# One wait for all start-up loads becomes a signal for each load, in a fused cross-attention and mixture-of-experts kernel

**Profiler page.** The page is one execution under the profiler, slowest core; times in us unless marked ns, Lnnn a source line. Parts: engine busy times, 40 slices in busy tenths (PEclk is TensorE's granted clock), DMA queues, the critical chain, the costliest instruction groups (busy, mean ns, idle before and its releaser), DMA issues.

```text
span 914.9 us, 14519 instructions
## 1 busy us (share of the span) xinstructions
PE 801.5 (88%) x4800; PEld 656.7 (72%) x4800; DVE 593.5 (65%) x1691; ACT 571.3 (62%) x890; POOL 538.3 (59%) x622
## 2 busy tenths in 40 slices
PE   1847657999999999999999999999999999889998
PEld 1535435778777777878777877777787877767887
DVE  2469685867676867768586777786777858642221
ACT  1555667676668676767767666867676776633221
POOL 2447586766667584848686666768484858541010
PEclk9977577999999999999999999999999999989999
DMA  8300101020200202020102020110202010101010
GB/s 253 103 8 1 19 12 47 1 73 6 69 3 25 53 12 59 12 64 14 59 1 72 7 70 1 35 43 12 59 13 64 3 59 1 59 1 59 1 58 11
DMA packets 37355, 34.84 MB, mean 38 GB/s; under 512 B 23153, under 2 KB 34078, under 8 KB 35230
## 3 DMA queue, kind: packets, MB, share of 16 engines
q1 hardware_dynamic: 34934, 28.88, 11.3%
q0 software_dynamic: 1248, 4.73, 1.5%
q10 hardware_dynamic: 1096, 0.29, 0.2%
HBM read 28.30 MB, written 4.33 MB: 36 GB/s over the span
## 4 chain that ended last, share of the span: by engine, by line
PE 45%; ACT 22%; issue 15%; DVE 9%; POOL 5%; DMA 3%; ACTq 0%; POOLq 0%; DVEq 0%
PE y_ps L827 18%; PE h_ps L814 11%; ACT signs L533 10%; ACT hid L584 5%; PE m_ps L778 5%; ACT over L535 4%; PE s_ps L769 4%; POOL over L337 3%; DVE fsum L955 3%; PE m_ps L722 3%; DMA sw_all<-sw_scratch 2%; DVE fold_b L961 2%; ACT xn L481 1%; DVE g L1080 1%; PE m_ps L803 1%
## 5 line engine op out<-in xcount | busy, mean ns | idle before, releaser
L337 POOL TENSOR_TENSOR over<-S,tau 128x1232 f32<-128x1232 f32 x128 | 286.6, 2251 | 232.7 <-DVE tau L973 230.1
L827 PE MATMUL y_ps<-w_sb,hid 128*128 128x256 f32 x1152 | 281.5, 388 | 39.9 <-ACT hid L584 30.2
L814 PE MATMUL h_ps<-x1nT,w_sb 128*128 128x256 f32 x1152 | 275.6, 382 | 0.0
L827 PEld LDWEIGHTS y_ps<-w_sb,hid 128*128 128x128 f32 x1152 | 212.8, 191 | 86.1 <-ACT hid L584 57.7
L814 PEld LDWEIGHTS h_ps<-x1nT,w_sb 128*128 128x128 f32 x1152 | 215.2, 191 | 30.4 <-issue 3.0
L955 DVE TENSOR_REDUCE fsum<-over 128x16 f32<-128x1232 f32 x96 | 137.4, 1431 | 40.7 <-ACT over L535 40.6
L535 ACT ACTIVATE over<-over 128x1232 f32<-128x1232 f32 x128 | 155.6, 1228 | 3.0
L584 ACT ACTIVATE hid<-g 128x512 f32<-128x512 f32 x144 | 89.6, 622 | 65.2 <-DVE g L1080 64.7
L1080 DVE SCALAR_TENSOR_TENSOR g<-h_ps,sw_all 128x512 f32<-128x512 f32 x128 | 87.5, 684 | 58.0 <-PE h_ps L814 36.8
L533 ACT ACTIVATE signs<-over 128x1232 bf16<-128x1232 f32 x96 | 117.1, 1220 | 7.4 <-POOL over L337 7.2
L952 DVE TENSOR_TENSOR fold_a<-signs 128x640 bf16<-128x640 bf16 x96 | 55.7, 580 | 47.2 <-ACT signs L533 47.2
(11 more groups left out here) (104 smaller groups left out, 922.4 us busy)
## 6 DMA issues: line engine op xcount, KB each, us to landing
sw_all<-sw_scratch SPq DMA_DIRECT2D x16, 1024.0 KB, 5.2
x_sb<-in_x SPq DMA_DIRECT2D x16, 256.0 KB, 2.7
w_sb<-in_w POOLq DMA_DIRECT2D x2, 2048.0 KB, 12.1
out_y<-wk_sb SPq DMA_DIRECT2D x16, 256.0 KB, 5.6
sw_all<-in_ctx SPq DMA_DIRECT2D x1, 1078.0 KB
v_block<-v_all SPq DMA_DIRECT2D x56, 9.6 KB
wk_sb<-in_wk SPq DMA_DIRECT2D x1, 256.0 KB
wv_sb<-in_wv SPq DMA_DIRECT2D x1, 256.0 KB
```

What stands on the lines that cost most here:

```text
L337: return pool.tensor_tensor(dst, S[:, p, t], tau[:, p, t].rearrange("p (h o) -> p h o", o=1).broadcast_to([P, NH, NK]), ALU.subtract)
L814: last = pe.matmul(h_ps[:, i % 2, c, :], w1_sb[:, e, k, c * P:(c + 1) * P], x1nT[:, p, k, :], start=(k == 0), stop=(k == KC - 1))
L827: last = pe.matmul(y_ps[:, t, :], hid[:, i % 2, c, t * P:(t + 1) * P], w2_sb[:, e, c, :], start=(i == 0 and t == 0 and c == 0), stop=(i == ...
```

**Old kernel.**

| What | Value |
|---|---|
| median of 3 runs | 917.6 us (917.48 to 919.5) |
| the profiled execution | 916.7 us, of which the span is 914.9 us |
| mean granted TensorE clock | 0.957 of full |
| busy: PE, DVE, ACT, POOL | 88%, 65%, 62%, 59% of the span |
| moved by DMA | 34.84 MB, mean 38 GB/s |

**Task.**

```python
x = x + xattn(layernorm(x), ctx, ctx, Wq, bq, Wk, bk, Wv, bv, Wo, bo)
x = x + ffn(layernorm(x), gate_w, lb_bias, w1, w2, cfc, cproj)

# xattn: 16 heads of 16 features
scores = einsum('bhqd,bhkd->bhqk', qh, kh) * 0.25
attn = sparsemax(scores)              # clip(scores - tau, 0); tau makes each row sum to 1
out = einsum('bhqk,bhkd->bhqd', attn, vh) @ Wo + bo

# ffn: 8 experts, the best 2 of each token by logits + lb_bias, and a shared expert
w = sigmoid(selected logits); w = w / (sum(w) + 1e-6)
moe = sum over experts of w_e * (square(relu(x @ w1_e.T)) @ w2_e.T)
y = moe + square(relu(x @ cfc.T)) @ cproj.T
```

**Patch.** The five edits:

- Each start-up load (or pair of loads used together) has a semaphore of its own, and the wait for it stands ahead of its first use in the engine that uses it. The common wait and `w_att` are gone.
- The expert weights and the gate weight are issued by SP, behind the attention loads, and no longer by GpSimd. SP's order of the attention loads changes: queries' weight and x of element 1 go ahead of the values' weight and the 14 contexts.
- The initial raising of the 67 Signals is split: GpSimd takes 34 (after its constants), TensorE 33 (before its first matmul).
- ScalarE issues four of its loads, then its first sigmoid (now on a constant, after the constants are set), then the four other loads.
- ScalarE does `pair_context(0)` ahead of the norm of element 0.

```diff
@@ -156,8 +156,12 @@
         y_ps = ps("y_ps", [P, T, D])
         m_ps = ps("m_ps", [P, 2, BANK])
 
-        w_att, w_ffn, consts, spare_step = (plain(n) for n in ("w_att_loaded", "w_ffn_loaded", "consts_set",
-                                                               "spare_step"))
+        w_ffn, consts, spare_step = (plain(n) for n in ("w_ffn_loaded", "consts_set", "spare_step"))
+        ident_loaded, bk_loaded, bq_loaded, heads_loaded, rows_loaded, gate_rows_loaded = (
+            plain(n) for n in ("ident_loaded", "bk_loaded", "bq_loaded", "heads_loaded", "rows_loaded",
+                               "gate_rows_loaded"))
+        wk_loaded, wq_loaded, wv_loaded, wo_loaded = (plain(n) for n in ("wk_loaded", "wq_loaded", "wv_loaded",
+                                                                         "wo_loaded"))
         x_loaded = [plain(f"x_loaded_{p}") for p in range(2)]
         ctx_loaded, more_loaded = plain("ctx_loaded"), plain("more_loaded")
...
@@ -284,10 +287,17 @@
 
             sp.dma_start(ctx_sb[:, 0:2], ctx_in[0:2].rearrange("b k d -> k b d")).then_inc(ctx_loaded, 16)
             sp.dma_start(x_sb[:, 0], x[0].rearrange("(t p) d -> p t d", p=P)).then_inc(x_loaded[0], 16)
-            for dst, src in ((wk_sb, wk), (wv_sb, wv), (wq_sb, wq), (wo_sb, wo)):
-                sp.dma_start(dst[:], chunked(src)).then_inc(w_att, 16)
+            sp.dma_start(wk_sb[:], chunked(wk)).then_inc(wk_loaded, 16)
+            sp.dma_start(wq_sb[:], chunked(wq)).then_inc(wq_loaded, 16)
+            sp.dma_start(x_sb[:, 1], x[1].rearrange("(t p) d -> p t d", p=P)).then_inc(x_loaded[1], 16)
+            sp.dma_start(wv_sb[:], chunked(wv)).then_inc(wv_loaded, 16)
             sp.dma_start(ctx_sb[:, 2:], ctx_in[2:].rearrange("b k d -> k b d")).then_inc(more_loaded, 16)
-            sp.dma_start(x_sb[:, 1], x[1].rearrange("(t p) d -> p t d", p=P)).then_inc(x_loaded[1], 16)
+            sp.dma_start(wo_sb[:], chunked(wo)).then_inc(wo_loaded, 16)
+            sp.dma_start(gate_sb[:], chunked(gate_w)).then_inc(w_ffn, 16)
+            sp.dma_start(w1_sb[:, 0:E], w1.rearrange("e (k p) n -> p e k n", p=P)).then_inc(w_ffn, 16)
+            sp.dma_start(w1_sb[:, E], chunked(cfc)).then_inc(w_ffn, 16)
+            sp.dma_start(w2_sb[:, 0:E], w2.rearrange("e (k p) n -> p e k n", p=P)).then_inc(w_ffn, 16)
+            sp.dma_start(w2_sb[:, E], chunked(cproj)).then_inc(w_ffn, 16)
             for b in range(NB + 3):
                 turn(b, b % 2, 1 - b % 2, new=b < NB - 2, late=2 <= b < NB + 2, old=b >= 3)
             sp.wait_ge(out_stored.sem, out_stored.at(NB - 1))
@@ -295,18 +305,12 @@
 
         @block.gpsimd
         def _(pool):
-            for s in signals:
-                pool.sem_inc(s.sem, s.per)
-            pool.sem_inc(x_loaded[1], 8)
             for t, v in ((ones, 1.0), (neg_half_pow, -0.5), (exponents[:, 0:2 * T], 0.5), (exponents[:, 2 * T:], -0.5),
                          (picked[:, :, 2 * E:], 1e-6)):
                 pool.memset(t[:], v).then_inc(consts, 1)
-            pool.wait_ge(w_att, 16 * N_ATT_LOADS)
-            pool.dma_start(w1_sb[:, 0:E], w1.rearrange("e (k p) n -> p e k n", p=P)).then_inc(w_ffn, 16)
-            pool.dma_start(w1_sb[:, E], chunked(cfc)).then_inc(w_ffn, 16)
-            pool.dma_start(w2_sb[:, 0:E], w2.rearrange("e (k p) n -> p e k n", p=P)).then_inc(w_ffn, 16)
-            pool.dma_start(w2_sb[:, E], chunked(cproj)).then_inc(w_ffn, 16)
-            pool.dma_start(gate_sb[:], chunked(gate_w)).then_inc(w_ffn, 16)
...
@@ -319,6 +323,8 @@
 
             def new_keys(b):
 
+                if b == 0:
+                    pool.wait_ge(heads_loaded, 16)
                 pool.wait_ge(k_taken.sem, k_taken.at(b // 2))
...
@@ -461,15 +471,17 @@
 
         @block.scalar
         def _(act):
-            for dst, src in ((ident, ident_in), (head_of, head_of_in), (iota, iota_in),
-                             (bq_sb, bq), (bk_sb, bk)):
-                act.dma_start(dst[:], src).then_inc(w_att, 16)
-            act.dma_start(bv_sb[:], row(bv, NK)).then_inc(w_att, 16)
-            act.dma_start(bo_sb[:], row(bo, P)).then_inc(w_att, 16)
-            act.dma_start(lb_sb[:], row(lb_bias, P)).then_inc(w_att, 16)
-            act.wait_ge(w_att, 16 * N_ATT_LOADS)
-
-            act.activation(sigm[:, 0, :], iota[:], ACT.Sigmoid)
+            act.dma_start(ident[:], ident_in).then_inc(ident_loaded, 16)
+            act.dma_start(bk_sb[:], bk).then_inc(bk_loaded, 16)
+            act.dma_start(bq_sb[:], bq).then_inc(bq_loaded, 16)
+            act.dma_start(head_of[:], head_of_in).then_inc(heads_loaded, 16)
+            act.wait_ge(consts, N_CONSTS)
+
+            act.activation(sigm[:, 0, 0:T], neg_half_pow[:], ACT.Sigmoid)
+            act.dma_start(bv_sb[:], row(bv, NK)).then_inc(rows_loaded, 16)
+            act.dma_start(bo_sb[:], row(bo, P)).then_inc(rows_loaded, 16)
+            act.dma_start(lb_sb[:], row(lb_bias, P)).then_inc(gate_rows_loaded, 16)
+            act.dma_start(iota[:], iota_in).then_inc(gate_rows_loaded, 16)
 
...
@@ -598,7 +614,6 @@
                             pair_context(i + 1)
 
                 if b == 0:
-                    pair_context(0)
                     pair_keys(0)
                 if new:
...
@@ -657,13 +672,15 @@
                 if new:
                     sign_relu(b, p, 1, 1)
 
+            pair_context(0)
             turns(act, turn, lambda: new_norm(0, 0))
 
 
         @block.tensor
         def _(pe):
-            pe.wait_ge(w_att, 16 * N_ATT_LOADS)
-            pe.wait_ge(consts, N_CONSTS)
+            for s in signals[1::2]:
+                pe.sem_inc(s.sem, s.per)
+            pe.wait_ge(ident_loaded, 16)
 
...
@@ -698,6 +717,8 @@
 
             def pair_values(i):
 
+                if i == 0:
+                    pe.wait_ge(wv_loaded, 16)
                 pe.wait_ge(v_taken.sem, v_taken.at(i - 1))
                 for j in range(2):
...
@@ -898,8 +923,6 @@
         def _(dve):
             for t, v in ((v_block, 0.0), (signs[:, :, :, :, NK:SW - 1], 26.0), (signs[:, :, :, :, SW - 1:], 25.0)):
                 dve.memset(t[:], v).then_inc(consts, 1)
-            dve.wait_ge(w_att, 16 * N_ATT_LOADS)
-            dve.wait_ge(consts, N_CONSTS)
 
             def norm_stats(b, t, src, stats, mv, minus, veps, chain, ready):
```

More of the change, by code:

```diff
@@ L224, in xattn_moe_kernel @@
         PAIRS = NB // 2
-        N_ATT_LOADS = 4 + 8
         N_CONSTS = 8
@@ L303, in _ @@
                 pool.memset(t[:], v).then_inc(consts, 1)
-            pool.wait_ge(w_att, 16 * N_ATT_LOADS)
-            pool.dma_start(w1_sb[:, 0:E], w1.rearrange("e (k p) n -> p e k n", p=P)).then_inc(w_ffn, 16)
-            pool.dma_start(w1_sb[:, E], chunked(cfc)).then_inc(w_ffn, 16)
-            pool.dma_start(w2_sb[:, 0:E], w2.rearrange("e (k p) n -> p e k n", p=P)).then_inc(w_ffn, 16)
-            pool.dma_start(w2_sb[:, E], chunked(cproj)).then_inc(w_ffn, 16)
-            pool.dma_start(gate_sb[:], chunked(gate_w)).then_inc(w_ffn, 16)
+            for s in signals[0::2]:
+                pool.sem_inc(s.sem, s.per)
+            pool.sem_inc(x_loaded[1], 8)
             pool.wait_ge(consts, N_CONSTS)
@@ L329, in new_residual @@
             def new_residual(b, p):
+                if b == 0:
+                    pool.wait_ge(rows_loaded, 16 * 2)
                 pool.wait_ge(x_loaded[p], x_loads(b))
@@ L387, in late_pick @@
             def late_pick(m):
+                if m == 0:
+                    pool.wait_ge(gate_rows_loaded, 16 * 2)
                 pool.wait_ge(gate_chain.sem, gate_chain.at(m))
@@ L497, in pair_keys @@
             def pair_keys(i):
+                if i == 0:
+                    act.wait_ge(bk_loaded, 16)
                 act.wait_ge(k_done.sem, k_done.at(i))
@@ L510, in new_queries @@
             def new_queries(b):
+                if b == 0:
+                    act.wait_ge(bq_loaded, 16)
                 act.wait_ge(s_done.sem, s_done.at(b - 1))
@@ L689, in pair_keys @@
             def pair_keys(i):
+                if i == 0:
+                    pe.wait_ge(wk_loaded, 16)
                 pe.wait_ge(ctxT_taken.sem, ctxT_taken.at(i))
@@ L718, in new_queries @@
             def new_queries(b):
+                if b == 0:
+                    pe.wait_ge(wq_loaded, 16)
                 pe.wait_ge(xT_taken.sem, xT_taken.at(b))
@@ L783, in late_output @@
             def late_output(m):
+                if m == 0:
+                    pe.wait_ge(wo_loaded, 16)
                 for t in range(T):
@@ L919, in pair_values @@
             def pair_values(i):
+                if i == 0:
+                    dve.wait_ge(rows_loaded, 16 * 2)
                 dve.wait_ge(v_done.sem, v_done.at(i))
@@ L1047, in late_gate @@
             def late_gate(m):
+                if m == 0:
+                    dve.wait_ge(gate_rows_loaded, 16 * 2)
                 dve.wait_ge(logits_sigm.sem, logits_sigm.at(m))
```

**After the run.** The edit saved 1.3% of the run time.

The changed kernel takes 905.25 us (median of 4 runs, 904.02 to 907.05) against 917.54 us (913.13 to 919.5): a ratio of 0.9874, 95% interval 0.9834 to 0.9914. The forecast was 905.5, within 901.5 to 910. The profiled execution took 905.91 us, its span 904.0 us.

A forecast was written before the change was run, and what follows sets the result against it. Bound by a chain of small steps over all engines up to turn 3, then by TensorE. Profiled 916.7 minus 12.1 us at the mark gives 904.6, plus 0.9 for the median: 905.5 us, range 901.5 to 910.

The forecast's parts named there:

- The chain of the start moves everything behind it: Up to turn 3, small steps over all engines form a chain; starting 12.1 us earlier makes the total 12.1 us shorter.
- the mark: Start of TensorE's key matmuls in turn 0: forecast to move from 19.82 to 7.72 us, ends 7.1 and 8.3.
- Split waits: At the start, engines no longer wait for all twelve loads; ScalarE's list then sets the mark at 7.72 us.
- The weights leave GpSimd's path: Before GpSimd's first power, five expert transfers' issues, 3.84 us, leave the path.
- ScalarE's list is the longest path: At the start, ScalarE's loads, table load, sigmoid and four more issues lead to the context copy at 7.27 us.
- The late issues: ScalarE's last four load issues, after the sigmoid's end at 4.17 us: 3.1 us, between about 2.5 and 3.7.
- the drain of about 1380 ns: Skill page's addition to ScalarE's table load; if real, mark and total 1.38 us later; left out of the sum.
- Counts on TensorE cost zero: TensorE's 33 initial raisings, at GpSimd's 0.088 us each, end at 3.6 us, off the path.
- The key weight lands at 5.6: Keys' weight, third on SP's queue, lands at 5.6 us at 0.244 MB per us.
- The backlog on SP has slack: Third x load, behind the expert weights on SP, lands near 36 us, needed at 49: 13 us of slack.
- The clock, 1.9 to 3.8 us either way: In turns 0 to 2, one or two matmul groups may change TensorE clock level: 1.9 to 3.8 us either way.
- low clock in other groups of turns 0 to 2: Sign in the changed kernel's profile that would make the prediction wrong; no size given.

The follow-up runs named there:

- 2.2 us at the mark (17.64): Changed kernel with the common wait for all start-up loads put back on all four compute engines, new load order kept: ratio 0.9963 to the kernel before.
- 2.9 us gave 4.8 us: Kernel before with only the five expert-weight loads moved from GpSimd to SP, behind its attention loads: ratio 0.9948 to the kernel before.
- 5.2 us (14.59): Changed kernel with the common wait put back and SP's attention loads in the old order: ratio 0.9943 to the kernel before.
- fillers: Unused TensorE matmuls added to the changed kernel with all counts on GpSimd: at the start 0.9842, start and turn 0 0.9846, start and turn 2 0.9902.

**Why the prediction was right, step by step.**

- *The chain of the start moves everything behind it.* Right: the mark moved 12.55 us, the time 12.3 by the medians. Shown also by its parts: 2.2 us at the mark (17.64) gave 3.4 us, 2.9 us gave 4.8 us, 5.2 us (14.59) gave 0.57% or 5.2 us. No single execution shows it so closely: from the mark to the first expert matmul the profiled kernels without fillers took 120.6 to 126.4 us (129.5 with the weights on GpSimd, where the contexts came late).
- *Split waits.* Right, and the largest part: 7.3 us of the mark. I had not seen that the new load order would make a common wait far worse (17.64).
- *The weights leave GpSimd's path.* Right: the power follows the statistics at once (6.46 us). Put back, the queries were 1.34 us later, 1.3 forecast. Missed was the second effect, the contexts' share of the DMA engines.
- *ScalarE's list is the longest path.* Wrong, though the sum held: the path ran over TensorE's raisings (next point). The late issues took 0.57, 0.36, 0.75 and 0.60, done at 6.07 us; I had 3.1 us for them and 7.27. They cost 2.4 us with gaps, the low end of my range, and they began at 3.70 us, while the table load still ran, where I had them behind the sigmoid at 4.17. The table load was followed by the sigmoid 0.02 us after its 1.28: the drain of about 1380 ns that the Trainium skill ("ScalarE: Activation LUTs", on what ACT_TABLE_LOAD costs) adds did not show at this first load.
- *Counts on TensorE cost zero.* Wrong: about 0.16 us each, not 0.088. The transposes at 5.96, not the issues, released the context copy at 6.74. That is just short of the 0.17 at which I had them reach the path, but with ScalarE done at 6.07 they reached it sooner.
- *The key weight lands at 5.6.* Wrong: 6.95 us in this execution. The bytes queued before a load did not tell when it lands. Three terms, each off by 1 to 2 us, met within 0.5 us of the forecast mark. That the mark came so close is luck: the issues were too dear in the sum, the raisings too cheap.
- *The backlog on SP has slack.* Right: the x load landed 15.4 us before its use (I had 13), and the weights were in by 30 us, not 34.
- *The clock, 1.9 to 3.8 us either way.* Right in size: executions of one kernel lie 4 us apart at turn 3, though no run shows how much of that the clock makes. I had also named low clock in other groups of turns 0 to 2 as a sign that the prediction is wrong. In the first profiled execution it came (first scores, 2.85 us), and the time held: the sign was badly chosen, since the same kernel shows it in one execution and not in the next. Such a spread is enough for the two profiled executions to differ by 10.8 us and the medians by 12.3; that it is the reason is not shown.

**What to carry to other kernels.**

Wait for each load at its first use, and read which load ends the wait after each change of their order. Put bulk loads that are needed late behind the urgent ones on the same queue rather than on one beside them, and look how long the next urgent load then stands behind them. In the starting turns compare kernels by a mark in the timeline, over several executions, since the low clock there moves by more than a small edit is worth.

**What was not expected of the hardware.**

- Raising a semaphore cost about 0.16 us on TensorE (33 of them, ready at 5.96 us) and 0.088 us on GpSimd (68 in 5.98 us).
- Eight query matmuls took 3.76 us in one execution and 1.96 in another, with the same start of 11.14 us and the same list before them; the granted clock reads 1.00 from 11 to 14.8 us in both, so I read which of the two levels (1.2 or 2.4 GHz) it was from the durations, not from that column. That it was the clock is an inference. The transfers do not explain it: there were fewer in the slow execution (246 against 291 GB/s in that stretch).
- With the expert loads on GpSimd's queue (2.81 MB in 20 us) SP's queue moved 2.38 MB, against 4.65 MB when all went through SP.
